# Token mixer of a vision tower: decay factors from ScalarE, another order of fractions, and a fourth power buffer

## The edit

The decays of chunks 0 to 2 and 6 to 10 are made on ScalarE alone, one activation for each pair of tokens: Exp of the row of steps, with the decay rate as the scale of each partition. Those of 0 to 2 stand ahead of the first phases. Only chunks 3 to 5 still take exponents from GpSimd, with a single Exp. GpSimd makes all eight angle parts first, then `c_sum` (which was VectorE's) and the three exponents, then all powers in a row. VectorE makes fractions 0 to 4 ahead of the tables and 5 to 7 ahead of the first coefficients. The power buffers become four, those of the negated sines three, those of the fractions five; the negated sines of chunks 0 to 4 come among the phases, the later ones behind the copies of sums. `whole_first` shares room with the fourth power buffer.

```diff
--- before.py
+++ after.py
@@ -51,9 +51,10 @@
 PHASE_PARTS = 8
 PJ = NJ // PHASE_PARTS
 NRUN = NPH - PH_FIRST
-E1_BUFS = 3
-FRAC_BUFS = 4
-DEC_BATCHES = [(0, 3), (3, 5), (5, 7), (7, 9), (9, NCH)]
+E1_BUFS = 4
+NEG_BUFS = 3
+FRAC_BUFS = 5
+DEC_EARLY, DEC_BATCH = 3, 6
 ROOT2 = float(np.sqrt(2.0))
 
 STACK = 3
@@ -129,7 +130,7 @@
         g_im = [sb(f"g_im{n}", [P, 512], stack=ea) for n in range(2)]
         k_im = sb("k_im", [P, CJ, L0, NC], stack=ea)
         k_re = sb("k_re", [P, CJ, L0, NC], stack=ea)
-        sin_neg = [sb(f"sin_neg{n}", [P, CJ, MID], stack=ea) for n in range(2)]
+        sin_neg = [sb(f"sin_neg{n}", [P, CJ, MID], stack=ea) for n in range(NEG_BUFS)]
         frac = [sb(f"frac{n}", [P, PJ, NRUN], stack=ea) for n in range(FRAC_BUFS)]
         c_all = sb("c_all", [P, 2, NJ, NC], stack=ea)
         c_sum = sb("c_sum", [P, NJ, NC], stack=ea)
@@ -138,7 +139,7 @@
         e_tmp = sb("e_tmp", [P, NJ, L0], stack=ea)
         e_imag = sb("e_imag", [P, NJ, L0], stack=ea)
         dec_in = sb("dec_in", [P, NJ, L0], stack=ea)
-        whole_first = sb("whole_first", [P, NJ, PH_FIRST], stack=ea)
+        whole_first = e1_re[3][:, :, :].rearrange("p j l -> p (j l)")[:, 0:NJ * PH_FIRST].rearrange("p (j l) -> p j l", l=PH_FIRST)
         frac_first = sb("frac_first", [P, NJ, PH_FIRST], stack=ea)
         steps_i = sb("steps_i", [P, NPH + NDEC], I32, stack=ea)
         pars = sb("pars", [P, 5, NJ], stack=ea)
@@ -245,6 +246,7 @@
         half_sine_ready = sem("half_sine_ready")
         turns_ready = sem("turns_ready")
         exponents_ready = sem("exponents_ready")
+        channels_summed = sem("channels_summed")
         decay_ready = sem("decay_ready")
         e1_ready = sem("e1_ready")
         neg_ready = sem("neg_ready")
@@ -354,10 +356,6 @@
             j0, k = CHUNKS[c]
             return (j0 + k - 1) // PJ
 
-        def batch_of(c):
-
-            return [n for n, (c0, c1) in enumerate(DEC_BATCHES) if c0 <= c < c1][0]
-
         def room_free(eng, n):
 
             if n < 2:
@@ -456,7 +454,7 @@
                 (j0, k), u = CHUNKS[c], c % E1_BUFS
                 js = slice(j0, j0 + k)
                 pool.wait_ge(trig_ready, 3 * (part_of(c) + 2))
-                pool.wait_ge(decay_ready, batch_of(c) + 2)
+                pool.wait_ge(decay_ready, c + 2)
                 if c >= E1_BUFS:
                     pool.wait_ge(positions_summed, 2 * (c - E1_BUFS + 1))
                 hi, lo = slice(MID, L1), slice(0, MID)
@@ -466,33 +464,18 @@
                 run = sin_t[:, js, PH_RUN:NPH]
                 g.tensor_tensor(e1_im[u][:, 0:k, hi], run[:, :, 0:MID], dec[:, js, hi], ALU.mult).then_inc(e1_ready, 1)
                 pool.wait_ge(neg_ready, c + 1)
-                g.tensor_tensor(e1_im[u][:, 0:k, lo], sin_neg[c % 2][:, 0:k, :], dec[:, js, lo], ALU.mult).then_inc(e1_ready, 1)
+                g.tensor_tensor(e1_im[u][:, 0:k, lo], sin_neg[c % NEG_BUFS][:, 0:k, :], dec[:, js, lo], ALU.mult).then_inc(e1_ready, 1)
 
             pool.wait_ge(steps_ready, 1)
             pool.wait_ge(u_ready, 1)
             pool.wait_ge(angle_ready, 1)
-            turn_part(0)
-            turn_part(1)
-            for c in range(0, 3):
+            for n in range(PHASE_PARTS):
+                turn_part(n)
+            pool.wait_ge(b_c_loaded, 32)
+            g.tensor_tensor(c_sum[:, :, :], c_all[:, 0, :, :], c_all[:, 1, :, :], ALU.add).then_inc(channels_summed, 1)
+            for c in range(DEC_EARLY, DEC_BATCH):
                 exponents(c)
-            for n in range(2, 5):
-                turn_part(n)
-            powers(0)
-            turn_part(5)
-            exponents(3)
-            exponents(4)
-            powers(1)
-            turn_part(6)
-            turn_part(7)
-            exponents(5)
-            exponents(6)
-            powers(2)
-            exponents(7)
-            exponents(8)
-            powers(3)
-            exponents(9)
-            exponents(10)
-            for c in range(4, NCH):
+            for c in range(NCH):
                 powers(c)
             pool.wait_ge(positions_summed, 2 * NCH)
 
@@ -565,17 +548,23 @@
 
                 j0, k = CHUNKS[c]
                 act.wait_ge(trig_ready, 3 * (part_of(c) + 2))
-                if c >= 2:
-                    act.wait_ge(e1_ready, 4 * c - 4)
-                a.activation(sin_neg[c % 2][:, 0:k, :], sin_t[:, j0:j0 + k, NPH - 1:PH_RUN:-1], ACT.Copy,
+                if c >= NEG_BUFS:
+                    act.wait_ge(e1_ready, 4 * (c - NEG_BUFS + 1))
+                a.activation(sin_neg[c % NEG_BUFS][:, 0:k, :], sin_t[:, j0:j0 + k, NPH - 1:PH_RUN:-1], ACT.Copy,
                              scale=-1.0).then_inc(neg_ready, 1)
 
-            def decays(n):
-
-                c0, c1 = DEC_BATCHES[n]
+            def decays_at_once(c0, c1):
+
                 js = slice(CHUNKS[c0][0], sum(CHUNKS[c1 - 1]))
-                act.wait_ge(exponents_ready, c1)
-                a.activation(dec[:, js, :], dec[:, js, :], ACT.Exp).then_inc(decay_ready, 1)
+                act.wait_ge(exponents_ready, c1 - c0)
+                a.activation(dec[:, js, :], dec[:, js, :], ACT.Exp).then_inc(decay_ready, c1 - c0)
+
+            def decays(c):
+
+                j0, k = CHUNKS[c]
+                for j in range(j0, j0 + k):
+                    ins = a.activation(dec[:, j, :], steps[:, NPH:NPH + L1], ACT.Exp, scale=sm["ar"][:, j:j + 1])
+                ins.then_inc(decay_ready, 1)
 
             def positions(c):
 
@@ -587,34 +576,32 @@
                                  bank[c % 2 * 2 + h][:, 0:k * GCOLS].rearrange("p (i x) -> p x i", i=k),
                                  ACT.Copy).then_inc(positions_kept, 1)
 
+            for c in range(DEC_EARLY):
+                decays(c)
             phases(0, frac_first[:, :, :], slice(0, NJ), slice(0, PH_FIRST))
             a.activation(sm["sh"], frac_first[:, :, PH_RUN + 1], ACT.Sin, scale=-0.5 * TURN_IN).then_inc(half_sine_ready, 1)
             act.wait_ge(half_sine_ready, 1)
             a.activation(sm["q2"], sm["sh"], ACT.Square, scale=ROOT2).then_inc(half_sine_ready, 1)
             phase_part(0)
+            negate_sines(0)
             phase_part(1)
+            negate_sines(1)
             act.wait_ge(colsum_summed, 1)
             act.wait_ge(router_summed, 1)
             a.activation(colsum[:, :], bank[0][:, 0:NB * 2 * HD], ACT.Copy).then_inc(colsum_kept, 1)
             a.activation(rw_sum[:, :], bank[0][:, P:P + NE], ACT.Copy).then_inc(router_sum_kept, 1)
-            decays(0)
-            negate_sines(0)
-            negate_sines(1)
             for n in range(2, PHASE_PARTS):
                 phase_part(n)
-            decays(1)
-            negate_sines(2)
-            decays(2)
-            positions(0)
-            negate_sines(3)
-            decays(3)
-            positions(1)
-            negate_sines(4)
-            decays(4)
-            for c in range(2, NCH):
+                if n in (3, 5, 7):
+                    negate_sines(n // 2 + 1)
+            decays_at_once(DEC_EARLY, DEC_BATCH)
+            decays(DEC_BATCH)
+            for c in range(NCH):
                 positions(c)
-                if c + 3 < NCH:
-                    negate_sines(c + 3)
+                if c + DEC_BATCH + 1 < NCH:
+                    decays(c + DEC_BATCH + 1)
+                if c + 5 < NCH:
+                    negate_sines(c + 5)
 
             def weight_high(n):
                 room_free(act, n)
@@ -767,8 +754,8 @@
             fraction(0)
             dve.wait_ge(ex_ready, 2)
             ch.mark(stt(s["xr"], grown, 1.0, s["tnh"], ALU.add, ALU.mult))
-            fraction(1)
-            ch.mark(tt(c_sum[:, :, :], c_all[:, 0, :, :], c_all[:, 1, :, :], ALU.add))
+            for n in range(1, 5):
+                fraction(n)
             dve.wait_ge(half_sine_ready, 2)
             k2 = ch.mark(ts(priv["m"], s["q2"], -1.0, 1.0, ALU.mult, ALU.add))
             dve.wait_ge(trig_ready, 3)
@@ -780,7 +767,6 @@
             dve.wait_ge(decay_ready, 1)
             ch.mark(tt(e0_re[:, :, :], dec0, cos_t[:, :, 0:L0], ALU.mult))
             ch.link(tt(e0_im[:, :, :], dec0, sin_t[:, :, 0:L0], ALU.mult))
-            fraction(2)
             fr, fi = bcast(priv["fr"], 2, L0), bcast(priv["fi"], 2, L0)
             ch.mark(tt(tab_re, fr, e0_re[:, :, :], ALU.mult))
             k = ch.mark(tt(e_tmp[:, :, :], fi, e0_im[:, :, :], ALU.mult))
@@ -804,7 +790,8 @@
                 def channels(t):
                     return bcast(t, 2, L0)
 
-                dve.wait_ge(angle_ready, min(c + 5, PHASE_PARTS + 1))
+                dve.wait_ge(angle_ready, PHASE_PARTS + 1)
+                dve.wait_ge(channels_summed, 1)
                 ch.mark(tt(both(k), table(tab_re), channels(c_sum[:, js, :]), ALU.mult))
                 n = ch.mark(tt(k_re[:, 0:k, :, :], table(tab_sum), channels(c_all[:, 1, js, :]), ALU.mult))
```

(6 more changed lines are left out.)

## What the kernel has to compute

```python
def _s4d_kernel(log_dt, C, B, inv_A_real, A_imag, L):      # L = 1024, 128 tokens, 64 modes, C from x
    dt = jnp.exp(log_dt)
    A = -jnp.exp(inv_A_real) + 1j * A_imag
    dtA = A * dt[:, None]
    Cc = Bc * Cc * (jnp.exp(dtA) - 1.0) / A
    V = jnp.exp(dtA[:, :, None] * jnp.arange(L))
    return 2.0 * jnp.einsum('chn,hnl->chl', Cc, V).real
h = _s4d_kernel(...)                                        # 16 x 128 x 1024
h = h + attention(layernorm(h))                             # 32 query heads, 8 key heads, causal
h = h + router_mix(layernorm(h))                            # 64 experts, top 8
```

## The kernel as it stood

| what | value |
| --- | --- |
| median of 3 runs (lowest to highest) | 209.18 us (208.42 to 210.57) |
| the profiled execution's own time | 205.19 us |
| its span on the slowest core, core 5 | 202.9 us |
| shares of the span busy: PE, DVE, ACT, POOL | 77%, 70%, 45%, 60% |
| mean granted TensorE clock, core 5 | 0.934 |
| first `powers` of GpSimd starts, last ends | 21.21 us, 81.66 us |
| last matmul of the mixer ends (chain) | 83.83 us |
| one `exponents` on GpSimd, 128x768 | 1.435 us |
| one fraction on VectorE (two operations, 40.88 and 41.60) | 1.40 us |
| one chunk's coefficients on VectorE (37.93 to 40.84) | 2.91 us |
| the tables on VectorE (L785 to L794, 18.25 to 23.25) | 5.00 us |

### One profiled run, no edit

The page is one execution under the profiler, slowest core; times in us unless marked ns, Lnnn a source line. Parts: engine busy times, 40 slices in busy tenths (PEclk is TensorE's granted clock), DMA queues, the critical chain, the costliest instruction groups (busy, mean ns, idle before and its releaser), DMA issues.

```text
span 202.9 us, 3459 instructions; the slowest of 8 cores (199.4 to 202.9 us)
## 1 busy us (share of the span) xinstructions
PE 155.9 (77%) x1312; PEld 131.3 (65%) x1312; DVE 141.2 (70%) x281; ACT 90.9 (45%) x155; POOL 120.9 (60%) x115
## 2 busy tenths in 40 slices
PE   0093059002839988899999999998999799999983
PEld 0093059002839988799999999778553558588750
DVE  5799999960290896386844679366659898946864
ACT  5685944368561552393730435150652523102251
POOL 4693899806999999049993596045249525801010
PEclk9999999955795999999999999996999999999997
DMA  4983000000000000005777389970480000000005
GB/s 74 244 266 146 3 0 3 0 0 2 0 3 0 3 0 3 0 3 128 220 227 207 123 180 259 205 224 1 103 206 1 3 0 0 3 0 0 2 0 208
DMA packets 8736, 15.49 MB, mean 76 GB/s; under 512 B 3024, under 2 KB 4304, under 8 KB 8720
## 3 DMA queue, kind: packets, MB, share of 16 engines
q1 hardware_dynamic: 8720, 15.27, 27.9%
HBM read 11.08 MB, written 1.05 MB: 60 GB/s over the span
## 4 chain that ended last, share of the span: by engine, by line
PE 51%; POOL 22%; issue 8%; DMA 7%; DVE 5%; ACT 3%; SPq 3%; DVEq 0%; POOLq 0%; ACTq 0%
PE bank L1134 7%; POOL dec L452 5%; POOL e_re L465 4%; POOL e_im L467 4%; PE bank L1283 4%; POOL e_re L464 4%; DMA wkv<-w_kv 4%; PE bank L1126 4%; PE bank L1285 4%; PE bank L1284 4%; POOL e_im L469 3%; DMA q_stack<-q_hi 3%; PE bank L1158 3%; PE bank L1160 3%; PE bank L1159 2%
## 5 line engine op out<-in xcount | busy, mean ns | idle before, releaser
L1104 PE MATMUL bank<-g_re,e_re 64*128 64x128 f32 (+1 forms) x256 | 30.2, 316 | 29.7 <-ACT x_t L586 13.9
L371 POOL TENSOR_TENSOR w_lo<-raw,w_hi 128x1024 fp32r<-128x1024 f32 x16 | 37.7, 2383 | 15.6 <-ACT w_hi L622 15.5
L1104 PEld LDWEIGHTS bank<-g_re,e_re 64*128 64x128 f32 x256 | 24.1, 225 | 30.7 <-issue 24.9
L1104 PE MATMUL bank<-g_im,e_im 64*128 64x128 f32 (+1 forms) x256 | 29.2, 307 | 0.0
L1104 PEld LDWEIGHTS bank<-g_im,e_im 64*128 64x128 f32 x256 | 24.0, 225 | 0.0
L836 DVE BATCH_NORM_STATS2 bst<-bank 128x6 f32<-128x512 f32 x20 | 12.9, 688 | 9.4 <-PE bank L1126 8.5
L514 POOL TENSOR_SCALAR_AFFINE_SELECT p_t<-p_t 128x1024 f32<-128x1024 f32 x8 | 8.7, 1092 | 17.8 <-ACT p_t L674 17.8
L1158 PE MATMUL bank<-xt_hi,w_hi 128*128 128x256 f32 x64 | 19.3, 302 | 0.0
L622 ACT ACTIVATE w_hi<-raw 128x1024 fp32r<-128x1024 f32 x16 | 16.6, 1054 | 5.1 <-DMA raw<-w_q 5.1
L1160 PE MATMUL bank<-xt_hi,w_lo 128*128 128x256 f32 x64 | 18.8, 294 | 0.0
L814 DVE TENSOR_TENSOR g_re<-bank,k_re 128x480 f32<-128x480 f32 (+1 forms) x11 | 7.0, 637 | 16.9 <-PE bank L1104 16.9
(11 more groups left out here) (183 smaller groups left out, 406.6 us busy)
## 6 DMA issues: line engine op xcount, KB each, us to landing
raw<-w_q SPq DMA_DIRECT2D x8, 512.0 KB, 5.9
raw<-w_out SPq DMA_DIRECT2D x8, 512.0 KB, 5.5
q_stack<-q_hi SPq DMA_DIRECT2D x16, 128.0 KB, 3.1
q_stack<-q_lo SPq DMA_DIRECT2D x8, 128.0 KB, 2.8
out<-h SPq DMA_DIRECT2D x4, 256.0 KB, 2.0
c_all<-c_in SPq DMA_DIRECT2D x1, 640.0 KB, 6.7
wkv<-w_kv SPq DMA_DIRECT2D x1, 512.0 KB, 7.8
bo_all<-bo SPq DMA_DIRECT2D x1, 512.0 KB, 5.9
```

The lines of the kernel that those rows point to most:

```text
L371: ops.tensor_tensor(w_lo[:, n % KD, :], raw[n % SLOTS][:, :], w_hi[:, n % KD, :].bitcast(F32), ALU.subtract)\
L1104: ins = mm(bank[u * 2 + h][:, cols], e1[c % E1_BUFS][rows, i, :], gt[u][rows, cols], start=first, stop=not first, skip_group_check=True)
```

## A guess before measuring

GpSimd bounds the mixer: first powers at about 21 us, three chunks to 32, Exp at 34.2, eight chunks to 62.3, last sum 2.2 later at 64.5 instead of 83.8. 19 us less gives 190 us, between 186.5 and 195.

## On the chip

The kernel now needs 8.6% less time.

The changed kernel took 187.46 us in the median (185.82 to 190.17, 5 runs) beside 208.42 us (207.12 to 210.57, 5 runs) of the kernel before. The ratio is 0.914, with a 95% interval of 0.907 to 0.921: 8.6%, or about 18 us.

The account below looks back on a forecast made before the run.

Parts of the forecast that it names:

- GpSimd is the path: Token mixer, up to its last sum at 83.8 us: the chain of waits runs through GpSimd.
- its work counts whole: Mixer on GpSimd: what this stage saves reaches the kernel's end whole; eight exponents of about 1.45 us each go.
- the 7.4 us wait for a negated sine: GpSimd between its powers: stands 7.4 us behind a negated sine that waits on ScalarE behind all phases.
- the first powers start at about 21 us as before: GpSimd's start: angles, c_sum and three exponents take 8.1 + 1.3 + 4.4 us from 7.1 us, so powers start about 21.
- The wait at chunk 3: GpSimd, powers done at 32 us, needs the Exp of three chunks, which ScalarE ends at about 34.2 us.
- ScalarE has room for six activations a chunk: ScalarE in the mixer: six activations of 0.28 us are 1.7 us beside 1.5 us of copies in 3.64.
- The way to the other side: TensorE in mixer stays at lower clock, 5.25 us a chunk, ending at 87.6 us: 213 us; slower by over 1%, 0.03.
- The total: Mixer's last sum at 64.5 us instead of 83.8: 19 us less.
- the rest of the kernel keeps its length: After the mixer: everything hangs on its last sum, so the saving should reach the end whole.

## Afterwards

### Why the prediction was right, and where its sum was off

The main cause: GpSimd sets the pace of the token mixer, and the change leaves it nothing but its eleven chunks of powers, without most of the work and waits that stood between them. From its first power to its last it took 60.45 us before and 43.14 after; 11.2 us of decay exponents and 3.1 of angle parts left that stretch, and its wait fell from 7.4 to 4.1 us. The mixer's end, when VectorE can go on with the finished sums, moved from 82.6 to 65.4 us in the median of the cores, and the kernel from 208.42 to 187.46 us, ratio 0.914 (0.907 to 0.921).

- That GpSimd is the path, and that its work counts whole: right. With five of the eleven chunks' exponents put back on GpSimd the mixer ended 6.8 us later, for 6.7 us of exponents, and the ratio rose from 0.914 to 0.943 (0.927 to 0.959).
- That the 7.4 us wait for a negated sine comes from phases made late: right for most of it. With only VectorE's fractions moved ahead of its coefficients in the kernel before, that wait fell from 7.2 to 1.6 us on a core where it could be compared, and the mixer ended 5.6 us sooner there.
- What the prediction didn't ask is whether the parts work alone. They don't: with only the exponents of chunks 3 to 10 taken off GpSimd in the kernel before, the mixer ended 0.2 us sooner (ratio 0.989), since the freed time became waits for negated sines, 15.8 us for the first of them. With VectorE's old order back in the changed kernel GpSimd waited 16.6 us for one Exp, and 13.3 of the 17.2 us were gone. Fractions first and the exponents off GpSimd, together in the kernel before, gave 8.1 us. The 9.1 us that are left fit the fourth power buffer, the place of the negated sines and the angle parts; of these only the buffer was tried by itself.
- That the first powers start at about 21 us as before: right, 20.75, though the sum of the channel tensors took 1.54 us of GpSimd instead of the 1.3 put for it.
- The wait at chunk 3, put at 2.2 us (from 32.0 to 34.2): the term that was mis-sized. It was 4.1 us on that core (31.7 to 35.8), and 3.0 to 4.1 over the cores. The prediction let ScalarE's last phase (the sines and cosines of the last part of the angles) begin as soon as VectorE's last fraction was there, at 28.6 us. In the trace that fraction came at 29.4, and ScalarE wasn't free: it had begun the sixth of its eight phases at 26.4 us and had three phases and two sine copies to do, gapless to 32.2, before the table load and the 2.1 us Exp. The late fraction makes about half of the 1.5 us by which the Exp ended later than forecast, the backlog the other half.
- That ScalarE has room for six activations a chunk: right. Six lasted 1.85 us, beside about 1.5 us of copies and negations in a chunk of 3.64. One activation of 128 columns with a rate for each partition as scale lasted 0.388 us, and 18 took 5.35 us, or 0.297 each. The Trainium skill, "ScalarE: Activation LUTs", section "What ACT_TABLE_LOAD costs", states 280 ns plus 0.833 ns a column for an activation with one such operand, and an overlap of about 93 ns between neighbours; by that rule an estimate is 387 ns and 294 ns of pace, and the trace agrees.
- The way to the other side, TensorE held at the lower clock through the whole mixer, did not come about. TensorE began at 32.45 us, after 16.7 us idle, at 0.50, 1.2 GHz, and its first chunk took about 5.5 us; from 40 us on the clock was 1.00, and it kept up with GpSimd. The Trainium skill, "TensorE: Matmul & The Clock Gate", section "What's actually happening", says that the lower clock is the state at rest and that activity releases it; the trace agrees.
- The total: 19 us less were forecast, with the last sum at 64.5 instead of 83.8 us. On that core the last sum ended at 66.1 us, 17.8 less; the 1.6 us that are missing are those by which chunk 3 started late, at 35.8 instead of 34.2. That the rest of the kernel keeps its length was right: from the mixer's end on it took 118.2 us in the median of the cores both times. The ratio of 0.914 means about 18 us. The two medians differ by 21.0. As the mixer saved less than forecast, it is luck, from the spread between runs and cores, that 187.46 lies below the 190 us forecast.

With three power buffers instead of four in the changed kernel the mixer ended at 67.4 us, 2.0 later, because the powers of chunk 3 then waited for TensorE's slow first chunk.

### What to carry to other kernels

Where one engine's queue is the path, work taken off it counts only if what it then waits for comes sooner too: here taking eight exponents from between the powers gave 0.2 us by itself, while five of them cost 6.8 us where no wait followed. Follow the wait back over the engines (GpSimd for ScalarE's sine, ScalarE for VectorE's fraction) and order each queue by what the path needs next, ahead of work with slack such as the coefficients. When summing such a schedule, give each engine in the chain its own backlog, not only the time at which its last input arrives.

### What the runs showed of the hardware that was not expected

- A change of ScalarE's function table cost 1.28 us and nothing visible more: the copy ahead of it ended at 32.22 us, the load began at 32.23, and the Exp began at 33.53. The Trainium skill, "ScalarE: Activation LUTs", section "What ACT_TABLE_LOAD costs", adds a drain of about 1.38 us to the load; no such gap stands in this trace, and the measurement decides.
- VectorE and GpSimd held each other up in one operation. The sum of two channel tensors, 128x640, on VectorE in the kernel before took 0.81 and 0.83 us on cores 0 and 3, but 2.05 on core 5 and 1.66 to 2.16 on the others; VectorE's other operations of 128x640 took 0.82 and 0.81 us, with GpSimd idle. On core 5 the sum began 0.11 us after the start of an exponent of GpSimd and ended 0.7 us after that exponent's end; the operation of GpSimd behind it took 1.62 us, where its like took 1.04. On core 0 the sum began 0.09 us ahead of an exponent, and that exponent took 2.06 us where its neighbours took 1.47. So the later of the two seems to have stood still until the other was done; no run tried this by itself. On GpSimd, in the changed kernel, the sum took 1.54 us.
